# The butterflies, turn and mix of W2's third chunk move into later slots

### What does this kernel compute?

```python
def reference(X, W_in, b_in, W_out, b_out, gamma, beta, W1, W2, W3, c, wmod):
    x = X                                              # (16, 512, 512)
    mod = (silu(c) @ wmod).reshape(16, 6, 1, 512)
    sa, ca, ga, sb, cb, gb = (mod[:, k] for k in range(6))
    ga, gb = (sign(g) * maximum(abs(g), 0.25) for g in (ga, gb))
    h = layernorm(x) * (1 + ca) + sa
    x = x + ga * attn(h)
    h = layernorm(x) * (1 + cb) + sb
    return x + gb * ffn(h)

def attn(X):
    Xn = layernorm(X) * gamma + beta
    Q, K, V = split(Xn @ W_in + b_in, 3)               # W_in (512, 1536)
    K, V = rotary(K), rotary(V)
    A = 0.5 * sum(cos_sim(K) * cos_sim(V), axis=-2) + 0.5
    return (A[:, None, :] * Q) @ W_out + b_out + X

def ffn(x):                                            # W1, W3 (2048, 512), W2 (512, 2048)
    hidden = silu(x @ W1.T) * (x @ W3.T)
    return fwht(hidden) @ W2.T                         # Walsh-Hadamard transform of 2048, over sqrt(2048)
```

### What was edited?

The three butterfly steps of chunk 2 leave the list ahead of slot 0 and go to slots 4, 5 and 6 on VectorE, behind the K and V work of the slot. The first two steps of chunk 3 go one slot later, to 7 and 8, and chunk 2's low half from slot 8 to 9. On TensorE the turn goes from slot 6 to 8 and the mix from slot 8 to 9; both stand ahead of the slot's pieces. On ScalarE the copy goes from slot 6 to 8, ahead of the slot's attention, and the high half from slot 8 to 9, behind it. No instruction is added or taken away.

```diff
--- before.py
+++ after.py
@@ -628,10 +628,11 @@
                     prep_mod(5)
                 if j == 6:
                     turn_bounds(2)
-                    turn_w2(2)
                 if j == 7:
                     spread_bounds(2)
                 if j == 8:
+                    turn_w2(2)
+                if j == 9:
                     mix_w2(2)
                 if j == 10:
                     turn_bounds(3)
@@ -1088,16 +1089,13 @@
             prep_beta()
             transform_w2(1, 1)
             transform_w2(1, 2)
-            transform_w2(2, 0)
             in_bounds()
             k_chain[0] = -1
             x_stats(0, 0)
             moments(0, T, 0, mv_x, r_x)
             top_bounds(0)
-            transform_w2(2, 1)
             in_scales()
             w2_bound()
-            transform_w2(2, 2)
             q_top()
             top_bounds(1)
             for j in range(J):
@@ -1133,18 +1131,22 @@
                     residual_start(0, 0)
                 if j == 4:
                     w2_low(1)
+                    transform_w2(2, 0)
                     mod_bounds()
                 if j == 5:
                     wout_low()
+                    transform_w2(2, 1)
                     top_bounds(2)
                 if j == 6:
                     y_scales()
+                    transform_w2(2, 2)
+                if j == 7:
                     transform_w2(3, 0)
-                if j == 7:
+                if j == 8:
                     transform_w2(3, 1)
-                if j == 8:
+                    w13_bounds()
+                if j == 9:
                     w2_low(2)
-                    w13_bounds()
                 if j == 10:
                     w13_low(1)
             dve.sem_inc(final, T)
@@ -1374,7 +1376,7 @@
                     high_w2(1)
                     wout_high()
                     mod_value(4)
-                if j == 6:
+                if j == 8:
                     copy_w2(2)
                 if j == 13:
                     copy_w2(3)
@@ -1393,8 +1395,9 @@
                     norms_w13(*NORMS_13[5])
                     norms_w13(*NORMS_13[6])
                 if j == 8:
+                    norms_w13(*NORMS_13[7])
+                if j == 9:
                     high_w2(2)
-                    norms_w13(*NORMS_13[7])
                 if j == 10:
                     w13_high(0)
                     w13_high(1)
```

### Where does the old version spend its time?

How to read it: one execution, slowest core, us unless ns; L and a number is a source line. 1 busy time by engine, 2 the same in 40 slices (tenths; PEclk the granted TensorE clock), 3 DMA queues, 4 the chain that set the end, 5 groups by cost and what they waited for, 6 DMA issues and landing times.

```text
span 2817.2 us, 38062 instructions
## 1 busy us (share of the span) xinstructions
PE 2757.5 (98%) x12664; PEld 1254.6 (45%) x12664; DVE 1710.2 (61%) x4410; ACT 740.9 (26%) x1269; POOL 455.4 (16%) x516
## 2 busy tenths in 40 slices
PE   6789999999999999999999999999999999999999
PEld 2334444444444444444444444444444444444444
DVE  7887574756747475574747657474664747567411
ACT  5443322221222222222222222222222222212211
POOL 0102111121211112121111212111120211212111
PEclk8989999999999999999999999999999999999999
DMA  6443420302112030210303012030211203021110
GB/s 236 159 102 64 113 60 12 101 0 90 23 31 81 8 94 11 64 49 22 90 4 94 15 56 56 16 96 0 90 23 56 56 11 101 0 76 37 31 34 16
DMA packets 225242, 160.36 MB, mean 57 GB/s; under 512 B 175728, under 2 KB 177008, under 8 KB 222560
## 3 DMA queue, kind: packets, MB, share of 16 engines
q1 hardware_dynamic: 225120, 159.13, 20.1%
HBM read 83.34 MB, written 33.82 MB: 42 GB/s over the span
## 4 chain that ended last, share of the span: by engine, by line
PE 92%; DVE 4%; issue 1%; ACT 1%; DMA 1%; SPq 0%; POOL 0%; POOLq 0%; DVEq 0%; ACTq 0%
PE lin_ps L531 8%; PE lin_ps L533 8%; PE lin_ps L532 8%; PE gate_ps L531 8%; PE acc L559 8%; PE acc L561 8%; PE acc L560 8%; PE gate_ps L533 8%; PE gate_ps L532 8%; PE bank L531 7%; PE bank L532 7%; PE bank L533 7%; PE bank L577 0%; DMA w<-in_L_attn_W_in 0%; DVE w2t L831 0%
## 5 line engine op out<-in xcount | busy, mean ns | idle before, releaser
L1457 POOL TENSOR_TENSOR hl<-hid,hl 128x512 f16<-128x512 f32 x256 | 310.5, 1213 | 1839.8 <-ACT hl L1288 1839.8
L1066 DVE SCALAR_TENSOR_TENSOR hid<-lin_ps,u,hid 128x512 f32<-128x512 f32 x256 | 192.0, 750 | 492.3 <-PE lin_ps L533 450.8
L531 PE MATMUL gate_ps<-h2t,w 128*128 128x512 f16 x1024 | 388.7, 380 | 2.6 <-DMA h2t<-hbuf 2.5
L532 PE MATMUL gate_ps<-h2t,w 128*128 128x512 f16 x1024 | 388.8, 380 | 0.0
L533 PE MATMUL gate_ps<-h2t,w 128*128 128x512 f16 x1024 | 388.7, 380 | 0.0
L531 PE MATMUL lin_ps<-h2t,w 128*128 128x512 f16 x1024 | 388.1, 379 | 0.3 <-DVE hid L1066 0.3
L559 PE MATMUL acc<-w2t,hl 128*128 128x512 f16 x1024 | 388.1, 379 | 0.2 <-POOL hl L1457 0.2
L532 PE MATMUL lin_ps<-h2t,w 128*128 128x512 f16 x1024 | 388.1, 379 | 0.0
L533 PE MATMUL lin_ps<-h2t,w 128*128 128x512 f16 x1024 | 388.1, 379 | 0.0
L560 PE MATMUL acc<-w2t,hl 128*128 128x512 f16 x1024 | 388.1, 379 | 0.0
L561 PE MATMUL acc<-w2t,hl 128*128 128x512 f16 x1024 | 388.1, 379 | 0.0
(11 more groups left out here) (256 smaller groups left out, 3515.6 us busy)
## 6 DMA issues: line engine op xcount, KB each, us to landing
xa<-in_L_attn_X SPq DMA_DIRECT2D x16, 1024.0 KB, 5.7
x_rows<-xa SPq DMA_DIRECT2D x64, 256.0 KB, 2.1
xb<-x_rows SPq DMA_DIRECT2D x16, 1024.0 KB, 5.2
block_out<-xb SPq DMA_DIRECT2D x64, 256.0 KB, 2.0
ca<-mod_rows SPq DMA_DIRECT2D x32, 256.0 KB, 4.5
sa<-mod_rows SPq DMA_DIRECT2D x32, 256.0 KB, 5.1
w<-in_L_ffn_W SPq DMA_DIRECT2D x8, 1024.0 KB, 7.7
w<-in_L_wmod SPq DMA_DIRECT2D x6, 1024.0 KB, 7.3
```

Of the source, the lines that this page charges most:

```text
L531: pe.matmul(ps, lh, rh, start=k == 0, stop=False)
L532: pe.matmul(ps, lh, rl, start=False, stop=False)
L1066: dve.scalar_tensor_tensor(hid[:], lin_ps[:], u13[:, J + j:J + j + 1], hid[:], ALU.mult, ALU.mult).then_inc(hid_done, 1)
L1457: pool.tensor_tensor(hl[:, j % 2, 1], hid[:], hl[:, j % 2, 0], ALU.subtract).then_inc(lo_done, 1)
```

### How fast was the old version?

| | |
|---|---|
| median of 3 runs | 2818.97 us (2818.97 to 2819.39) |
| the profiled execution's own time | 2819.32 us |
| its span in the trace | 2817.2 us |
| TensorE busy | 2757.5 us, 98% |
| VectorE busy | 1710.2 us, 61% |
| ScalarE busy | 740.9 us, 26% |
| GpSimd busy | 455.4 us, 16% |
| mean granted TensorE clock | 0.991 of full speed |
| TensorE on the chain that ended last | 92% |

### What did the forecast say?

Matrix work was taken to bound nearly the whole run, but the change to act in the serial preparation. Later A columns, the mix and the end sum to 3.0 + 7 + 1 = 11 us: 2829.8 us, range 2825.5 to 2833.5.

### What happened to the run time?

About level: a run takes 0.35% more time than it did.

The changed kernel took 2828.42 us (median of 7 runs, 2827.84 to 2828.76) against 2818.97 us before (median of 7 runs, 2817.68 to 2819.39): 9.45 us more, ratio 1.0035, 95% interval [1.0026, 1.0044]. Its profiled execution took 2827.84 us with a span of 2825.7 us, 8.5 us more than the span before; the mean granted clock is 0.990 against 0.991.

A forecast was written before the change was run, and what follows sets the result against it.

The forecast's parts named there:

- The front: VectorE ahead of slot 0: two of chunk 2's butterfly steps are free, removing the third starts Q norms some 1.9 us sooner.
- The packed slots: VectorE, slots 4 to 6: three steps more, 7.3 us, one step less, 2.4; A columns net 3.0 us later.
- the early gain: Ahead of slot 0: without the third butterfly step, Q norms and all that hangs on them start some 1.9 us sooner.
- The mix: TensorE, slot 9: chunk 2's eight matmuls ahead of Q1 take about 10 us, about 7 us net of the warmed clock.
- Q1's warm start: TensorE, slot 9: the mix warms the clock for Q1, whose cold start cost some 3 us before.
- The last 1 us: Around the last Q value: ScalarE's copy of the high half ahead of it, possibly a cold start of W_out's matmuls; 1 us.
- the sum of 11 us: Whole forecast delay: 3.0 us at the A columns, 7 us for the mix, 1 us at the end.
- The rival: Slots 8 to 10: waits swallow the delay, mix hides behind ScalarE, early 1.9 us remain: 2817.1 us; chance of faster 0.05.

### Why was the prediction right in its outcome, and where it was off?

**Main cause.** The change made the kernel 9.45 us slower (2818.97 to 2828.42 us) mainly because chunk 2's mix, eight fp32 matmuls by the 128x128 Hadamard matrix, was put ahead of Q1 in TensorE's list. Q1 is the second of the four matrix products that make Q, and ScalarE and VectorE soon run out of other work while they wait for it. In the changed kernel the mix runs from 141.44 to 149.84 us; Q1 starts at 149.84 us instead of 138.84, and ScalarE then idles 6.60 us for it. With the turn, the copy, the mix and the two halves of chunk 2 moved and the butterflies in their old places, the kernel took 2824.64 us beside 2818.27, ratio 1.0023 [1.0013, 1.0033], 6.4 us. The remaining 3 us are what the butterflies add; that is a difference of two measurements (9.45 - 6.4), since moving the butterflies alone was not tried.

In the changed kernel's trace Q1's last condition, VectorE's reading of the columns of A (the weights that the attention gives to Q), was met by 141.3 us, but Q1 stood behind the mix and began when the mix was through, at 149.84 us, without any wait of its own. The Trainium skill, page "PSUM — Partial Sum Buffer", section "Engine vs sequencer instructions", says that matmuls start and complete in program order; the trace agrees.

**Where the 9 us arise in the trace.** VectorE's last fp16 low half of Q, behind which the product with W_out starts, comes 9.04 us later (151.30 to 160.34 us). This is the sum of five differences: the columns of A are read 2.47 us later; between them and Q1 there is 0.13 us more beside the mix; the mix takes 8.40 us; the matmuls of Q1 to Q3 take 7.66 us from first to last instead of 10.57, 2.91 us less, as none of them runs at the low clock; and from the last of them to the low half it is 2.84 us instead of 1.89, 0.95 us more. The last matmul of Q3 before and after, from TensorE's timelines:

```profile
149.41 0.38 PE L533 MATMUL bank<-z1t,win 128*128 128x512 f16 x1
```

```profile
157.50 0.38 PE L533 MATMUL bank<-z1t,win 128*128 128x512 f16 x1
```

**The front.** The prediction said that only the third butterfly step cost time ahead of slot 0 and that its removal gives 1.9 us. The kind was right: the wait for the norms of W_in grew from 1.99 to 6.87 us when the first step left, and with the first two steps put back in front VectorE still waited 1.37 us for TensorE before the Q norms, so those steps had been free. The size was a little high: from the end of those norms to the reading of the Q norms the trace gained 1.46 us (14.34 to 12.88), as VectorE now waits 0.97 us for TensorE's Q norms.

**The packed slots.** It said that VectorE has no free time in slots 4 to 6, that three steps of 2.4 us go in and one goes out, and that the A columns come 3.0 us later after the early gain. The stretch from V of tile 0 to the columns grew from 51.47 to 56.38 us, 4.91 us, about the length of two steps. The columns came 2.47 us later in the pair of traces; 1.07 us of the early gain is norms of W_in that ended earlier, which is not shown to be the change's, and without it they would have come about 3.5 us later. A run bears the term out: with the two free steps back in front the stretch shrank by 4.81 us and the time was 2823.99 us, ratio 1.0020 [1.0010, 1.0029] to before.

**The mix.** The prediction took 10 us for the mix from the window of chunk 3's, gave 3 us back for Q1's warm start, and called the net 7. This is the term that was off most: the mix itself took 8.40 us, at a mean granted clock of 0.82 where chunk 3's had 0.72 before. With the 0.13 us beside it and the 2.91 us given back, the net is 5.6 us in the trace. How long the mix runs at the low clock differs from trace to trace: with the butterflies in their old places it took 9.08 us at a mean of 0.76. The 3 us for the warm start were right. Before, the first 14 matmuls from Q1 on followed each other every 0.43 us, up to 144.8 us, at a granted clock of 0.50; now all follow every 0.22 us, at 1.00. The Trainium skill, page "TensorE: Matmul & The Clock Gate", section "Wait — 56ns, not 53.3ns?", gives 426.7 ns from start to start for 512 columns at 1.2 GHz and 215.7 ns at 2.4 GHz; the trace agrees with 0.43 and 0.22 us.

**The last 1 us** of the sum stood for two things: ScalarE's high half ahead of the last Q value, and perhaps a cold start of W_out's matmuls after TensorE's longer pause. The first alone measured 0.95 us in the trace: with the high half put ahead of Q1 instead, the step from the last matmul of Q to the last low half went back from 2.84 to 1.89 us. The second cost nothing. The pause did grow, from 2.35 to 3.29 us, and some of these matmuls fell to 0.43 us, but VectorE was busy with chunk 3's third butterfly and W1's low halves meanwhile, and the residual of tile 0 kept its distance from the last low half (5.87 us in both traces). So the forecast of 2829.8 us was 1.4 us above the measured time, and in the traces the sum of 11 us stands against 9.04: the mix 1.4 us too high, the columns 0.5 us.

**The rival** held that the waits of slots 8 to 10 would swallow the delay and leave only the early gain (2817.1 us). In part they did: VectorE had waited 2.22 us there for the high half of chunk 2 and 1.44 us for ScalarE's norms of W1 and W3, and its first low half of Q came only 0.22 us later (147.13 instead of 146.91 us) though the columns came 2.47 us later. But the path does not go through these waits. It goes through TensorE's list, where Q1 stood behind the mix, and VectorE's wait for Q1's high half is 6.34 us now. The two lines of VectorE before:

```profile
145.98 0.17 DVE L799 TENSOR_REDUCE bound<-n 128x1 f32<-128x16 f32 x1 [1.44 <-ACT hl L1246]
...
146.91 0.69 DVE L964 TENSOR_TENSOR prod<-vt,prod 128x512 f16<-128x512 f32 x1
```

**A link that the prediction missed.** The mix of chunk 2 depends on more than VectorE's columns. The load of the last quarter of W1 and W3 writes where chunk 2's butterfly data lies, so it waits for chunk 2's turn. The turn now ends at 131.1 us. The chain of waits of the changed kernel goes through it:

```profile
126.31 1.23 DVE w L826
...
127.59 3.49 PE acc L513 x16
...
131.13 5.42 DMA w<-in_L_ffn_W
...
136.64 0.24 ACT hl L1248
...
137.18 2.03 ACT hl L1248 x7
...
139.23 2.07 ACT h2t L1273 x4
```

The chain starts at the third butterfly step of chunk 2. Turn, load, W1's norms and the copy end at 141.3 us, later than the A matmuls, and the mix waits 0.73 us for the copy. So in slot 8 VectorE's weighing of V, from which the columns of A are made, no longer decides, but by less than a microsecond. With the first two butterfly steps back in front this wait was 1.27 us.

**What stays open.** Whether the mix's part of the loss goes when it stands behind Q3 was not tried. Cutting the mix to 8 columns gave back 4.17 us at the residual of tile 0 and 2.2 us by the medians or 3.1 us by the ratios (intervals [1.0014, 1.0034] and [1.0026, 1.0044], which overlap), and it left 3.4 us of mix in place. The place of ScalarE's high half is worth 0.95 us in the trace and nothing that the time resolves (1.0035 [1.0022, 1.0048] with it moved ahead of the Q values).

### What carries over to other kernels?

Idle time belongs to a place: an item that fills a wait is free only there, and the same item in a stretch where its engine is packed costs its full length (two butterfly steps: nothing in front, 4.8 us in slots 4 and 5). When a chain of steps over several engines is moved, price each step by what stands behind it in the same engine's list: here the matmuls of 8.4 us, which fell ahead of the product that ScalarE and VectorE waited for, cost about twice as much (6.4 us) as the moved butterflies (3 us). Also look for loads that wait for the moved step to free their memory.

### What did the runs show of the hardware?

With the mix cut to 8 columns, eight fp32 matmuls with a 128x128 matrix took 3.4 us, against 8.4 us with 512 columns. The short ones ran at a granted clock of 0.50 throughout, one every 0.43 us, and TensorE's weight loads were busy for all of the 3.40 us; at the same clock one with 512 columns took 1.71 us from start to start (175.00 to 176.71 us, in the fourth chunk's mix of the kernel before). They were followed by matmuls still at the low clock (0.43 us each up to 146.9 us). So a 64th of the columns left a quarter of the time at the same clock, and some of what was saved went to the next matmuls.
